# Transposes of the next group inside the second feed-forward product, divisors early, the second norm's row scale in the LSTM stage, and the attention state in the opening

**Profiler page.** One profiled execution on the slowest core, in us unless ns is written; L12 is line 12 of the kernel. 1 busy time (PEld: TensorE's weight loads), 2 busy tenths in 40 slices (PEclk: granted clock), 3 DMA queues, 4 the chain that ended last, 5 costly groups with the idle time before them and its releaser, 6 DMA issues. The chain is left out here.

```text
span 1965.3 us, 30395 instructions
## 1 busy us (share of the span) xinstructions
PE 1607.6 (82%) x10606; PEld 1327.2 (68%) x10606; DVE 1167.4 (59%) x2871; ACT 715.3 (36%) x1339; POOL 1108.7 (56%) x1087
## 2 busy tenths in 40 slices
PE   3882387777777777762999999999999993999996
PEld 2661266666666666662788888888888882888885
DVE  5893467676767677753243444334444344699998
ACT  2660144343444444422222223232232232454443
POOL 5664375555555555561677777777776200566653
PEclk8996698988989898985999999999999996999998
DMA  4774443333334333334354444445544212011111
GB/s 140 261 260 139 120 134 118 113 111 99 115 114 118 112 116 105 92 113 168 102 150 141 133 139 146 133 126 147 149 141 128 74 43 80 20 43 42 42 45 49
DMA packets 128913, 226.90 MB, mean 115 GB/s; under 512 B 15913, under 2 KB 92815, under 8 KB 128527
## 3 DMA queue, kind: packets, MB, share of 16 engines
q0 software_dynamic: 53664, 134.71, 24.0%
q1 hardware_dynamic: 75119, 90.49, 13.9%
HBM read 179.82 MB, written 45.32 MB: 115 GB/s over the span
## 5 line engine op out<-in xcount | busy, mean ns | idle before, releaser
L579 POOL DMA_INDIRECT ring<-table_dram,src_t x832 | 829.4, 997 | 466.9 <-issue 234.6
L1537 PE MATMUL psF<-h_split,w_ih 128*128 128x500 f32 (+1 forms) x1872 | 434.2, 386 | 2.0 <-DVE h_split L1419 2.0
L1537 PEld LDWEIGHTS psF<-h_split,w_ih 128*128 128x128 f32 x1872 | 337.3, 189 | 63.4 <-DVE h_split L1419 2.5
L1779 POOL TENSOR_TENSOR hg_split<-hg,hg_split 128x500 fp32r<-128x500 f32 (+1 forms) x104 | 145.2, 1406 | 123.1 <-ACT hg_split L1807 112.3
L1069 PE MATMUL psF<-x_split,w 128*128 128x500 f32 (+1 forms) x624 | 170.8, 423 | 38.2 <-DVE x_split L967 35.5
L1069 PEld LDWEIGHTS psF<-x_split,w 128*128 128x128 f32 x624 | 119.9, 204 | 72.0 <-DVE x_split L967 36.8
L1084 PE MATMUL psN<-w,ff_split 128*125 128x256 f32 x1200 | 157.4, 288 | 13.3 <-DVE ya L917 10.0
L1892 PE MATMUL psF<-z_split,e 128*128 128x500 f32 (+1 forms) x624 | 150.2, 387 | 16.6 <-DVE z_split L1822 16.6
L1084 PEld LDWEIGHTS psN<-w,ff_split 128*125 128x125 f32 x1200 | 148.1, 190 | 17.5 <-issue 13.9
L605 PEld LDWEIGHTS psG<-oh,ring 128*128 128x128 f16 x3328 | 100.6, 97 | 81.4 <-issue 68.3
L620 DVE TENSOR_TENSOR accT<-accT,psG 128x80 f32 x208 | 49.1, 236 | 171.4 <-PE psG L605 122.0
(11 more groups left out here) (195 smaller groups left out, 2770.2 us busy)
## 6 DMA issues: line engine op xcount, KB each, us to landing
ring<-table_dram,src_t POOLq DMA_INDIRECT x832
xs_dram<-xs_stage SPq DMA_DIRECT2D x12, 1024.0 KB, 4.8
xs<-xs_dram POOLq DMA_DIRECT2D x12, 1000.0 KB
g_xs<-xs_dram POOLq DMA_DIRECT2D x12, 1000.0 KB, 9.1
xin<-in_x SPq DMA_DIRECT2D x7, 896.0 KB, 6.6
xn_dram<-xnb SPq DMA_DIRECT2D x7, 896.0 KB, 8.3
table_dram<-xhl SPq DMA_DIRECT2D x7, 896.0 KB, 9.7
xng<-xn_dram SPq DMA_DIRECT2D x12, 500.0 KB
```

Source lines behind the costliest of these rows:

```text
L579: pool.indirect_dma_start(out=self.ring[:, t % RING, c, :], out_offset=None, in_=self.table[:, :], in_offset=bass.IndirectOffsetOnAxis(ap= ...
L1537: last = nc.tensor.matmul(psF[:, pos % F, 0:n], w_ih[:, wp, k, x * DH + m * P:x * DH + (m + 1) * P], h_s[:, xp, k, 0:n], start=(k == 0 and ...
L1779: pool.tensor_tensor(h_s[:, 1, m, 0:n], hx[:, m % 2, 0:n], h_s[:, 0, m, 0:n].bitcast(F32), ALU.subtract).then_inc(h_low, 1)
```

**Old kernel.**

| what | us |
|---|---|
| median of three runs | 1966.57 |
| the profiled execution | 1967.34, span 1965.3 |
| TensorE matmul busy | 1607.6 (82%) |
| VectorE busy | 1167.4 (59%) |
| GpSimd busy | 1108.7 (56%) |
| ScalarE busy | 715.3 (36%) |
| clearing the two halves of `accT` on GpSimd, in the front | 5.421 and 5.341 |
| first query product of the attention stage starts at | 205.10 |

**Task.**

```python
q_phi, k_phi = _phi(q), _phi(k)              # exp(x) below zero, x + 1 above
kv = jnp.einsum('blhd,blhe->bhde', k_phi, v)
k_sum = k_phi.sum(axis=1)
z = 1.0 / (jnp.einsum('blhd,bhd->blh', q_phi, k_sum) + 1e-06)
out = jnp.einsum('blhd,bhde,blh->blhe', q_phi, kv, z)
out = out.reshape(Bq, Lq, D_MODEL) @ Wo + bo
x = _layernorm(x + out, ln1_g, ln1_b)
ff = jax.nn.relu(x @ W1 + b1) @ W2 + b2
x = _layernorm(x + ff, ln2_g, ln2_b)
...
xn = _layernorm(x, axis=-1)
x = x + _L0_gnn_ref(xn, edge_index, ...) + _L0_mix_ref(xn[None], ...)[0]
x = x + _L0_ffn_ref(_layernorm(x, axis=-1)[None], ...)[0]
```

**Patch.** The front makes neither the attention state nor the first gathers: the state's products stand in the opening of the attention stage, beside the first queries, and its inputs and the first group's transposed rows are loaded during the front. The edge indices, the clearing of `accT` and the low parts of `wq` and `w1` are made between the front's tiles. The front's first loads are in another order, its last stores are cut in three. In `mix_order` the divisors and divisions follow their queries directly, the next group's transposes stand within `w2`, and `wo` follows the last part of `w1`. The bias `bo` is added to the loaded rows ahead of the attention sum. The scale and shift of the second norm (`out`) leave the attention stage; the LSTM stage applies them (`base`), and its buffer of results is now the one of the input rows. Three edge steps go from the attention stage to the opening of the LSTM stage.

```diff
+            load(0)
+            sp.dma_start(wk[:], io["mix_wkv"][:, :, 0:D]).then_inc(w_in[0], 16)
+            sp.dma_start(bk[:], io["mix_bkv"][:, 0:D]).then_inc(w_in[1], 16)
             sp.dma_start(dst_t[:], io["dst"]).then_inc(dst_in, 16)
-            load(0)
+            sp.dma_start(closed[:], io["closed"]).then_inc(edges_in, 16)
+            load(1)
             sp.dma_start(wq_raw, io["mix_wq"].rearrange("p k d -> p (k d)")).then_inc(raw_in[0], 16)
             sp.dma_start(w1_raw, io["mix_w1"].rearrange("p k d -> p (k d)")).then_inc(raw_in[1], 16)
-            load(1)
-            sp.dma_start(wkv[:], io["mix_wkv"]).then_inc(w_in, 16)
-            sp.dma_start(bkv[:], io["mix_bkv"]).then_inc(w_in, 16)
-            sp.dma_start(headm[:], io["headm"]).then_inc(w_in, 16)
-            sp.dma_start(wo[:], io["mix_wo"]).then_inc(w_in, 16)
-            sp.dma_start(src_t[:], io["src"]).then_inc(edges_in, 16)
-            sp.dma_start(closed[:], io["closed"]).then_inc(edges_in, 16)
+            sp.dma_start(src_t[:], io["src"]).then_inc(mix_w_in, 16)
             sp.dma_start(colb[:], io["mix_cols"]).then_inc(mix_w_in, 16)
+            sp.dma_start(headm[:], io["headm"]).then_inc(state_in, 16)
+            sp.dma_start(wv[:], io["mix_wkv"][:, :, D:2 * D]).then_inc(state_in, 16)
+            sp.dma_start(bv[:], io["mix_bkv"][:, D:2 * D]).then_inc(state_in, 16)
+            sp.dma_start(wo[:], io["mix_wo"]).then_inc(state_in, 16)
...
@@ -328,14 +341,6 @@
                                base=0, pattern=[[-1, P]], channel_multiplier=1).then_inc(made, 1)
             pool.memset(xnb[:, :, :, D:D + 1], 1.0).then_inc(made, 1)
             pool.iota(iota_w[:], [[1, W]], base=0, channel_multiplier=0, allow_small_or_imprecise_dtypes=True)
-            pool.memset(accT[:, 0, :], 0.0)
-            pool.wait_ge(to_reduce, 1)
-            pool.partition_all_reduce(nbase[:], low[:], P, RMAX).then_inc(reduced, 1)
-            pool.memset(accT[:, 1, :], 0.0)
-            for n, (w, raw) in enumerate(splits):
...
-                edges.gather(pool, t)
-            pool.wait_ge(to_reduce, 2)
-            pool.partition_all_reduce(anyall[:], anyout[:], P, RMAX).then_inc(reduced, 1)
+                if t == 2:
+                    pool.wait_ge(to_reduce, 1)
+                    pool.partition_all_reduce(nbase[:], low[:], P, RMAX).then_inc(reduced, 1)
+                elif t == 8:
+                    pool.memset(accT[:, 0, :], 0.0)
+                elif t == 13:
+                    pool.wait_ge(xs_out[0], 16)
+                    pool.dma_start(xs[:], io["xs_dram"][:, :, :, 0:GN].bitcast(F32R)).then_inc(xs_in, 16)
+                elif t == 16:
+                    pool.memset(accT[:, 1, :], 0.0)
+                elif t == 22:
+                    pool.wait_ge(raw_high, 1)
+                    pool.tensor_tensor(wq[:, 1, :, :].rearrange("p k d -> p (k d)"), wq_raw,
+                                       wq[:, 0, :, :].rearrange("p k d -> p (k d)").bitcast(F32), ALU.subtract)
+                elif t in (24, 27):
+                    k = (t - 24) // 3
+                    pool.wait_ge(raw_high, 2)
+                    pool.tensor_tensor(w1[:, 1, k, :], w1_raw[:, k * FF:(k + 1) * FF], w1[:, 0, k, :].bitcast(F32), ALU.subtract)
+                elif t == 32:
+                    pool.wait_ge(to_reduce, 2)
...
+            def lowest_nodes():
+
+                dve.wait_ge(dst_in, 16)
+                step(nc.vector.tensor_copy(dst_f[:], dst_t[:]))
+                step(nc.vector.tensor_reduce(low[:], dst_f[:].rearrange("p (s c) -> p s c", c=CPS), AX.X, ALU.min))
+                nc.vector.tensor_scalar(low[:], low[:], -1.0, None, ALU.mult).then_inc(to_reduce, 1)
+
+            def prepare_edges(s):
+
+                if s == 10:
+                    dve.wait_ge(reduced, 1)
+                    dve.wait_ge(edges_in, 16)
+                    step(nc.vector.scalar_tensor_tensor(out=nbase[:], in0=closed[:], scalar=-1.0, in1=nbase[:],
+                                                        op0=ALU.mult, op1=ALU.min))
+                elif s == 11:
+                    step.start(nc.vector.tensor_scalar(base_i[:], nbase[:], -1.0, None, ALU.mult))
+                elif s == 12:
+                    step(nc.vector.tensor_tensor(dst_rel[:].rearrange("p (s c) -> p s c", c=CPS),
+                                                 dst_f[:].rearrange("p (s c) -> p s c", c=CPS),
+                                                 nbase[:].rearrange("p (s o) -> p s o", o=1).to_broadcast([P, NSG, CPS]), ALU.add))
+                elif s == 13:
+                    step(nc.vector.tensor_scalar(outside[:], dst_rel[:], 0.0, None, ALU.is_lt))
+                elif s == 17:
+                    step(nc.vector.scalar_tensor_tensor(out=outside[:], in0=dst_rel[:], scalar=float(W), in1=outside[:],
+                                                        op0=ALU.is_ge, op1=ALU.max))
+                elif s == 18:
+                    step(nc.vector.scalar_tensor_tensor(out=outside[:], in0=dst_f[:], scalar=float(N), in1=outside[:],
+                                                        op0=ALU.is_lt, op1=ALU.mult))
+                elif s == 19:
+                    nc.vector.tensor_reduce(anyout[:], outside[:], AX.X, ALU.max).then_inc(to_reduce, 1)
+                elif s == 20:
+                    step(nc.vector.scalar_tensor_tensor(out=dst_rest[:], in0=dst_f[:], scalar=BIG, in1=outside[:],
+                                                        op0=ALU.add, op1=ALU.mult))
+                elif s == 24:
+                    nc.vector.tensor_scalar(dst_rest[:], dst_rest[:], -BIG, None, ALU.add).then_inc(rest_ready, 1)
+                elif s == 40:
+                    dve.wait_ge(reduced, 2)
+                    step(nc.vector.tensor_copy(flag_i[:], anyall[:]))
+
             for t in range(T):
                 stats(t)
-            dve.wait_ge(w_in, 64)
+            dve.wait_ge(w_in[1], 16)
             for s in range(TILES + 3):
...
                 if s < TILES:
                     if s % T == 0:
@@ -416,47 +469,16 @@
                     t = (s // T + 1) * T + j
                     if t < TILES:
                         stats(t)
+                if s == 1:
+                    lowest_nodes()
+                prepare_edges(s)
                 if 2 <= s < TILES + 2:
                     keys(s - 2)
                 if s >= 3:
                     feature_map(s - 3)
 
             dve.wait_ge(acc_done, TILES)
-            for h in range(K2):
-                nc.vector.tensor_copy(mom[:, h, :], psM[:, h, 0:D + 1]).then_inc(mom_saved, 1)
-            dve.wait_ge(mom_saved, K2)
-            dve.wait_ge(momT_ps, 1)
-            nc.vector.tensor_copy(momT[:], psE[:, 0, :].rearrange("p (c h n) -> p c h n", c=K2, h=K2)).then_inc(momT_saved, 1)
-            nc.vector.tensor_copy(ksum[:], psE[0:1, 1, 0:K2 * P].rearrange("p (h n) -> p h n", h=K2)).then_inc(momT_saved, 1)
-            for h in range(K2):
-                nc.vector.tensor_scalar(qdiv[:, h, :], headm[:], mom[:, h, D:D + 1], None, ALU.mult)
-            dve.wait_ge(kvT_ps, 1)
-            for h in range(K2):
-                nc.vector.tensor_tensor(kvmT[:, h, :], psT[:, 0, h * P:(h + 1) * P], headm[:], ALU.mult).then_inc(kvmT_saved, 1)
-            dve.wait_ge(kvwo_ps, 1)
-            nc.vector.tensor_copy(kvwo[:], psK[:, 0, :].rearrange("p (h e) -> p h e", h=K2))
-
-            dve.wait_ge(reduced, 1)
-            dve.wait_ge(edges_in, 32)
-            step(nc.vector.tensor_copy(dst_f, dst_t[:]))
-            step(nc.vector.scalar_tensor_tensor(out=nbase[:], in0=closed[:], scalar=-1.0, in1=nbase[:],
-                                                op0=ALU.mult, op1=ALU.min))
...
@@ -535,27 +565,6 @@
                     keys(s - 1)
                 if s >= 4:
                     moments(s - 4)
-
-            pe.wait_ge(mom_saved, K2)
-            for c in range(K2):
-                for h in range(K2):
-                    nc.tensor.transpose(psE[:, 0, (c * K2 + h) * P:(c * K2 + h + 1) * P], mom[:, h, c * P:(c + 1) * P], ident[:])
-            for h in range(K2):
-                last = nc.tensor.transpose(psE[0:1, 1, h * P:(h + 1) * P], mom[:, h, D:D + 1], ident[:])
-            last.then_inc(momT_ps, 1)
-            pe.wait_ge(momT_saved, 2)
-            pe.wait_ge(xT_saved, TILES)
-            for h in range(K2):
-                out = psT[:, 0, h * P:(h + 1) * P]
-                for c in range(K2):
-                    nc.tensor.matmul(out, wkv[:, c, D + h * P:D + (h + 1) * P], momT[:, c, h, :], start=(c == 0), stop=False)
-                last = nc.tensor.matmul(out, bkv[0:1, D + h * P:D + (h + 1) * P], ksum[0:1, h, :], start=False, stop=True)
-            last.then_inc(kvT_ps, 1)
-            pe.wait_ge(kvmT_saved, K2)
-            pe.wait_ge(kb_ready, TILES)
-            for h in range(K2):
```

(216 more changed lines are left out.)

174 lines of the change are left out of this document (80 added, 94 removed).

**Outcome.** New time over old: 0.942, so faster.

The changed kernel takes 1852.37 us (median of four runs, 1851.0 to 1852.97) against 1966.05 us before on the same chip: a ratio of 0.942, 95% interval 0.9404 to 0.9437. The profiled execution took 1852.97 us, its span is 1851.0 us.

| boundary, us from the span's start | before | after | change of the stretch that ends there |
|---|---|---|---|
| last sum of keys against inputs starts (front) | 155.4 | 175.6 | +20.2 |
| first query product | 205.1 | 179.4 | -45.9 |
| first matmul of the first product (`w1`) | 252.5 | 216.8 | -10.0 |
| last matmul of the second product (`w2`) | 876.8 | 769.5 | -71.6 |
| first product of the LSTM stage | 919.0 | 813.5 | +1.8 |

What follows compares the result with a forecast made beforehand. No engine was full in the attention stage; VectorE, busy 70% in its middle, would be the next bound, GpSimd's gathers close behind. 1966.6 - 40 (opening) - 55 (groups) + 2 (LSTM stage) gave about 1874 us, between 1828 and 1912.

Steps and rivals of the forecast that it cites:

- Groups: 55 us forecast: Attention stage's groups: reorder and fewer VectorE row operations win half of 117 us of TensorE waits, about 55 us.
- three of TensorE's waits: Attention groups: waits for divided queries, low parts and transposes, 56.2 + 35.5 + 25.2 = 117 us, all attacked by the reorder.
- Clock: TensorE's clock, granted at 0.90 in the middle of the attention stage, may rise a little with fewer pauses.
- Opening: 40 us forecast: Start of the attention stage: nearly all of TensorE's 42.6 us wait before the first queries goes; 40 us won.
- its new work against the earlier start: Front: index work and two `accT` clearings (5.421 and 5.341 us) cost about what the earlier start pays back.
- LSTM stage: 2 us lost forecast: LSTM stage: full on TensorE, so the moved scale is hidden; three more edge steps and their start cost about 2 us.
- The way to a slower end: Front stalls by 45 us, eating the opening; early reciprocals make groups lose a few us: 1975 us; chance of slower 0.03.

**Why the prediction was right in the sum and wrong in its parts.**

**Direction and size.** Forecast were 1874 us and a range of 1828 to 1912; measured, 1852.37, inside the range. The gain was 114 us instead of 92. The main cause is that TensorE waited less in the groups of the attention stage (from the first matmul of the first product to the last of the second, 624.3 to 552.7 us; its idle time there fell from 140.0 to 85.6 us). The largest part found is the places of the edge steps (the words `E`) in a group's order: the kernel before with nothing but these places moved took 1915.81 us instead of 1964.87 (ratio 0.9749, 0.9733 to 0.9765), and its groups 577.1 us, 47 us less. The second cause is the opening: the first product of the first group starts 35.7 us earlier. That the sum came out inside the range is in good part luck, as the prediction does not name the places of the edge steps.

**Groups: 55 us forecast, 71.6 measured, for another reason.** The prediction named three of TensorE's waits (divided queries, low parts, transposes; 117 us) and took half of them, by the new order of divisors and transposes and by the row operations that left VectorE. The three waits did go. But with the divisors put back late into the changed kernel it was not slower (1845.58 us, groups 8 us shorter) although the wait for divided queries returned with 46.8 us; early divisors only traded that wait for 45.3 us ahead of edge sums and 29.3 us of the divisors. Transposes put back alone cost 24 us in the groups, and together with the divisors 2 us. With transposes, divisors, scale and bias all put back the groups still took 568.2 us, 56 less than before, although the waits for divided queries (46.9 us) and transposes (25.1 us) were back. The step that failed is the reading of a wait's total as the worth of the part of the change that removes it.

**What the prediction passed over.** The order words of the edge steps moved with everything else. At a group's head VectorE added an edge sum, which waits for TensorE (2.38 us in one group), ahead of the low parts that TensorE itself waits for. With the norm's first half and the first low part put between the two edge steps of the kernel before, and nothing else, TensorE's wait for low parts fell from 35.5 to 8.0 us, and the kernel took 1936.1 instead of 1964.87 us. The more even places of the later edge steps gave the other 20 us there. VectorE's wait for edge sums in the groups was 43.3 us before, 24.2 with the head alone and 12.4 with all places moved; GpSimd's wait for free slots for its gathers was 158.1, 134.0 and 104.9 us. Which of the two waits makes these 20 us was not tried apart. In the changed kernel these later places are worth nothing (1852.78 us with them put back); by its trace VectorE's divisions hold the group up in either case, but no run has late divisions and the old places together in it. The parts of this change do not add.

The Trainium skill's page "PSUM — Partial Sum Buffer", section "Engine vs sequencer instructions", says that VectorE's queue is a strict FIFO; the trace agrees, as the low part of 0.68 us stood behind the addition that waited 2.38 us.

**Clock.** That it would rise a little with fewer pauses held: 0.91 to 0.93 over the groups, and 485.4 to 467.8 us for the same 3718 matmuls. Behind a wait of 2.67 us the granted clock was 0.50, the lower level of 1.2 GHz, and twelve matmuls took 5.37 us; behind 0.59 us, with that half of the norm moved, it was 1.00, and they took 3.00. So in this group the wait at the head of the product cost nearly as much again as its own length. That is no rule: over the eleven full groups behind the first in the kernel before, waits of 2.63 to 3.04 us were followed by twelve matmuls of 2.98 to 5.37 us, and with only the norm's half and the first low part moved the matmuls of the groups took 486.5 us, against 484.3 before. That gain was idle time, not clock.

**Opening: 40 us forecast, 35.7 measured, from two terms that were each off.** The wait of 42.6 us for the first rows went, and between the front's end and the first queries there are 3.8 us instead of 49.7; from there to the first product it is 10.0 us less. But the front ended 20.2 us later (155.4 to 175.6) though TensorE starts 13 us earlier in it, where the prediction had set its new work against the earlier start as even. The term that was left out is GpSimd's reduction over the partitions between the tiles: the instruction lasts 0.42 us, but GpSimd stands idle 5.88 us before and 7.04 us after it, and this happens twice. With the second one replaced by a copy the front ended 10.9 us earlier (164.7 us) and the kernel took 1844.69 us (ratio 0.9395, 0.9371 to 0.942, not clear of the changed kernel's 0.942). If the first one costs as much, which was not tried, the two make 22 of the 33 us by which the front grew from its first matmul on, and the index work and the clearings, which the prediction named, are the smaller part. The trace of the kernel before could have told: there GpSimd stood 5.95 us ahead of its second reduction and, behind the first, 7.34 us ahead of the next subtraction.

The Trainium skill's page "GPSIMD Engine Reference", section "2.1 Instruction dispatch", says that the first call of a freshly loaded kernel pays about 6 us in which the profile shows no instruction. The trace agrees for both calls: 5.71 and 5.88 us without an instruction ahead of the two reductions, each behind a pair of `MODIFY_POOL_CONFIG` entries. The page says nothing of the way back, where such a pair stands too, at 24.0 and 129.7 us, and the next subtraction starts 7.18 and 7.04 us behind the end of the reduction.

**LSTM stage: 2 us lost forecast, for three more edge steps there.** The stretch from the last second product to the first expert product became 2.4 us shorter (783.4 to 781.0), so the scale that moved there costs nothing that shows, as forecast; why the later stages, the unchanged experts among them (305.1 to 300.5), are some us shorter was not tried.

**The way to a slower end.** Feared were stalls of the front by 45 us, and early reciprocals that hold up the first product so that the groups win nothing. The first were real: the front ended 20 us later. Early divisions may have cost some 8 us in the groups (552.7 against 544.6 with them late, one trace each; the whole times are not clear of their scatter), far less than the rest brought.

**What stays open.** The places of the edge steps alone give 47 us in the kernel before; what the head's places are worth in the changed kernel was not tried. Transposes, divisors, scale and bias put back together cost 15.5 of the groups' 71.6 us, and the scale put back alone 13.5. Between these two lie some 9 us (577.1 against 568.2 us) that no run assigns; the second norm's place ahead of the first product on ScalarE is one candidate.

**What to carry to other kernels.**

The total of a wait is not what its removal is worth: undo the part, and see whether the wait only moves to the next instruction. Within an engine's fixed order, an operation that waits for another engine belongs behind the operations which that engine is waiting for; moving small background steps by a few places gave 49 us in the kernel before, where putting back transposes, divisors, scale and bias cost 15.5 us in the changed kernel's groups. An instruction of GpSimd with gaps around it, as here the reduction with 13 us for a row of 0.42, belongs outside a loop of tiles that depends on GpSimd, however short its row in the profile is.

**What was not expected of the hardware.**

A reduction over the partitions of 0.42 to 0.95 us stopped GpSimd for about 13 us each time it stood between ordinary operations, 5.7 to 5.9 us before it and 7.0 to 7.2 us behind it, each gap behind a pair of `MODIFY_POOL_CONFIG` entries; the second call of the program paid as much as the first. In the kernel before, a memset ran at once behind the first reduction, and the pair (22.3 us) and the gap of 7.34 us stood ahead of the subtraction behind that memset. A reciprocal of 128x500 took 3.26 us on VectorE, where a product or difference of that shape took 0.68.
